# Decoder layer on one core: first unit's loads and key swap at the front, set-up at step 8, and a running sum in PSUM that begins with a copy

**Profile.** The page is one execution under the profiler, slowest core; times in us unless marked ns, Lnnn a source line. Parts: engine busy times, 40 slices in busy tenths (PEclk is TensorE's granted clock), DMA queues, the critical chain, the costliest instruction groups (busy, mean ns, idle before and its releaser), DMA issues. The chain is left out here.

```text
span 2031.6 us, 27706 instructions
## 1 busy us (share of the span) xinstructions
PE 1838.3 (90%) x9556; PEld 909.0 (45%) x9556; DVE 1150.5 (57%) x2619; ACT 1196.9 (59%) x1635; POOL 1007.9 (50%) x1011
## 2 busy tenths in 40 slices
PE   2799999989999889999999989999999999999962
PEld 1544454444644435454454435445464434444441
DVE  3345546655467564736547574755546665566454
ACT  2266756656566765666656665665656665666532
POOL 2055445455544554545635454554554555445633
PEclk8799999999999999999999999998999999999985
DMA  5010000000200000010200000000010000000000
GB/s 152 1 44 20 1 1 1 11 22 11 52 11 1 1 21 1 1 32 1 63 1 11 1 1 21 1 11 22 11 42 1 1 1 22 1 1 1 22 0 11
DMA packets 22876, 32.02 MB, mean 16 GB/s; under 512 B 2576, under 2 KB 16976, under 8 KB 22736
## 3 DMA queue, kind: packets, MB, share of 16 engines
q1 hardware_dynamic: 22736, 30.26, 5.3%
HBM read 13.48 MB, written 4.19 MB: 9 GB/s over the span
## 5 line engine op out<-in xcount | busy, mean ns | idle before, releaser
L1236 ACT ACTIVATE probs<-key_scores 128x1024 f32<-128x1024 f32 x512 | 524.2, 1024 | 524.0 <-PE key_scores L961 401.1
L1791 POOL TENSOR_TENSOR prob_sum<-prob_sum,probs 128x512 f32<-128x512 f32 x384 | 505.5, 1317 | 157.6 <-ACT probs L1236 129.4
L981 PE MATMUL attended<-probs,v_all 128*64 128x512 f32 x2048 | 566.2, 626 | 0.1
L1473 DVE CUSTOM_DVE_ANT_0 relu<-max_scores,relu 128x512 f32<-128x512 f32 x512 | 333.0, 688 | 382.1 <-PE max_scores L929 381.0
L961 PE MATMUL key_scores<-q_high,k_chain 64*128 64x512 f32 x2048 | 464.7, 450 | 38.4 <-ACT probs L1236 37.3
L961 PEld LDWEIGHTS key_scores<-q_high,k_chain 64*128 64x128 f32 x2048 | 194.4, 186 | 487.8 <-issue 239.3
L1220 ACT ACTIVATE relu<-max_scores 128x1024 f32<-128x1024 f32 x256 | 261.2, 1020 | 29.9 <-PE max_scores L929 29.6
L929 PE MATMUL max_scores<-k_max,q_high 64*128 64x512 f32 x1024 | 214.4, 414 | 38.7 <-DVE row_max L1473 37.1
L1787 POOL TENSOR_TENSOR prob_sum<-probs 128x512 f32<-128x512 f32 x64 | 83.2, 1299 | 311.9 <-PE misc L991 239.1
L1489 DVE TENSOR_TENSOR running_sum<-running_sum,probs 128x512 f32<-128x512 f32 x320 | 221.9, 693 | 16.0 <-ACT probs L1236 6.7
L961 PE MATMUL key_scores<-q_low,k_chain 64*128 64x512 f32 x1024 | 205.4, 397 | 0.0
(11 more groups left out here) (426 smaller groups left out, 2164.2 us busy)
## 6 DMA issues: line engine op xcount, KB each, us to landing
k_chain<-k_chain SPq DMA_DIRECT2D x32, 256.0 KB, 3.8
buf_a<-in_x SPq DMA_DIRECT2D x8, 512.0 KB, 5.0
k_max<-k_max SPq DMA_DIRECT2D x16, 256.0 KB, 3.5
x_in<-in_x SPq DMA_DIRECT2D x7, 512.0 KB, 4.0
out_x<-buf_b SPq DMA_DIRECT2D x7, 512.0 KB, 2.9
heads_out<-in_qkv_wT SPq DMA_DIRECT2D x1, 1536.0 KB, 8.3
wo<-in_o_wT SPq DMA_DIRECT2D x1, 1024.0 KB, 13.1
rows_sb<-in_rows SPq DMA_DIRECT2D x1, 646.0 KB, 10.8
```

What stands on the lines that cost most here:

```text
L981: tensor.matmul(attended[head * HD:(head + 1) * HD, :], v_all[:, kt, g * HD:(g + 1) * HD], prob_slot(u, kt, head), start=kt == 0, stop=kt ...
L1236: scalar.activation(probs[(u * KT + kt) % len(probs)][:, :, :], key_scores[:, :, :], ACT.Exp).then_inc(S["exp"])
L1473: vector.tensor_tensor_reduce(out=relu[:, head, :], in0=max_scores[:, head, :], in1=relu[:, head, :], scale=1.0, scalar=-3.4e38, op0=ALU.a ...
L1791: gpsimd.tensor_tensor(prob_sum[1][:, :], prob_sum[1][:, :], probabilities, ALU.add).then_inc(S["prob_sum1"])
```

**Starting point.**

| | before |
|---|---|
| median of three runs | 2030.53 us (2024.03 to 2031.12) |
| profiled execution, its time and span | 2033.37 us, 2031.6 us |
| PE busy | 1838.3 us, 90% |
| DVE, ACT, POOL busy | 1150.5, 1196.9, 1007.9 us |
| key swap of `k_max`, from issue to landing | 3.5 us (median) |
| granted TensorE clock, 30 to 40, 40 to 50, 80 to 90, 100 to 110 us | 0.77, 0.50, 0.50, 1.00 |
| PE busy in 30 to 40, 40 to 50, 50 to 60 us | 0.13, 0.45, 8.98 us |
| set-up's value matmuls, 8 of `misc<-buf_a,buf_b`, four times | 1.09 us each time |
| later additions into `running_sum`, mean | 0.693 us |

**Reference program.**

```python
scale = R_SOFTPLUS_0 / sqrt(D) * softplus(scaling)      # D = 64
xq, xk, xv = split(layernorm(x) @ qkv_w.T + qkv_b)
scores = einsum('bqhd,bkhd->bhqk', xq * scale, repeat(xk, 4))
probs = softmax(scores, axis=-1)
out = einsum('bhqk,bkhd->bqhd', probs, repeat(xv, 4)) @ o_w.T + o_b
# cross attention: K, V from ctx_1024 @ Wkv + bkv, 16 heads of 16
# routed network: sigs from signatures_raw; table rows picked by argmax
```

**Change tried.**

1. The loads of `wo` and those of the set-up stand at the end of the prologue, behind the key swaps, with `wkv` and `ctxT` first. The prologue normalises, transposes and splits both chunks of x before the softplus; the query weights are scaled and split in two parts (256 columns before the key projections, 768 after). Padding and the zeroing of the table stand at the front of GpSimd's work.
2. The swap of `k_max` is a stage of its own, `max_swap`, placed as soon as the second chunk's difference is made; the maxima wait for it alone, the scores for `k_swap`. Each half has a semaphore of its own. This holds for every batch.
3. `setup` begins at step 8 rather than step -14; the value projections of the first half begin at step -3, the key and value projections of the second half at 2 and 6 (before: 0, 4, 8).
4. At kt = 0 VectorE copies the first tile's probabilities to `running_sum`; at kt = 1 it adds to that, where it had added the two SBUF tiles. GpSimd's sum is not changed.

```diff
@@ k_projection
     plan.put("k_split", b, half, c)
     plan.put("k_diff", b, half, c)
+    if c:
+        plan.put("max_swap", b, half)
@@ setup
-    for name in ("wq2", "wout2", "wkv", "ctxT", "mask", "sig", "cw1", "cw2"):
-        plan.put("load", name)
-    plan.put("table_zero")
-    for name in TABLE_PARTS:
-        plan.put("load", name)
-    yield LATE
     yield LATE
     plan.put("bq2")
@@ prologue
-    for name in ("consts", "qkv_w", "columns", "setup_rows", "rows", "wo"):
+    for name in ("consts", "qkv_w", "columns", "setup_rows", "rows"):
         plan.put("load", name)
...
-    first, second = x_prep(plan, 0), x_prep(plan, 1)
-    for generator, pieces in ((first, 4), (second, 2)):
-        for _ in range(pieces):
-            next(generator)
     plan.put("padding")
-    run(first)
+    plan.put("table_zero")
+    plan.put("x_stats", 0)
+    plan.put("x_norm", 0)
+    for c in range(KC):
+        plan.put_in_bank("x_T", 0, c)
+    plan.put("x_stats", 1)
+    for c in range(KC):
+        plan.put("x_split", 0, c)
+    plan.put("x_norm", 1)
     plan.put("split_k")
-    next(second)
-    plan.put("scale_q")
-    run(second)
-    plan.put("split_q")
+    for c in range(KC):
+        plan.put_in_bank("x_T", 1, c)
+        plan.put("x_split", 1, c)
+    plan.put("softplus")
+    plan.put("scale_q", 0)
+    plan.put("split_q", 0)
     for c in range(PER_BATCH):
         run(k_projection(plan, 0, 0, c))
+    plan.put("scale_q", 1)
+    plan.put("split_q", 1)
     plan.put("split_v")
+    for name in ("wkv", "ctxT", "mask", "sig", "wq2", "wout2", "cw1", "cw2", *TABLE_PARTS, "wo"):
+        plan.put("load", name)
@@ work_at_steps
-    for make, half, first in ((v_projection, 0, 0), (k_projection, 1, 4), (v_projection, 1, 8)):
+    for make, half, first in ((v_projection, 0, -3), (k_projection, 1, 2), (v_projection, 1, 6)):
         for c in range(PER_BATCH):
             at_step(first + c, "preps", make, 0, half, c)
-    at_step(-Q_AHEAD, "background", setup)
+    at_step(KT, "background", setup)
@@ attention
-            if kt:
-                plan.put("add", u, kt)
+            plan.put("add" if kt else "begin", *((u, kt) if kt else (u,)))
@@ SP
+            def max_swap(b, half):
+                sp.wait_ge(S["k_diff"], before("k_diff", "k_diff", b, half, 1) + 1)
+                sp.wait_ge(*after("k_full", "k_split", b, half, 1))
+                sp.wait_ge(*after("key_scores", "scores", last_unit(b, half), KT - 1))
+                swap(k_max, half, slice(0, SEQ), signal=f"max_swap{half}")
@@ PE, max_pair
-                pe.wait_ge(*after("k_swap", "k_swap", b, g // 2, 1))
+                pe.wait_ge(*after(f"max_swap{g // 2}", "max_swap", b, g // 2))
@@ DVE
+            def begin(u):
+                dve.wait_ge(*after("exp", "scores", u, 0))
+                dve.wait_ge(*after("prob_sum0", "add", u - 1, KT - 1))
+                vector.tensor_copy(running_sum[:, :], prob_slot(u, 0, 0)).then_inc(S["prob_sum0"])
+
             def add(u, kt):
                 probabilities = prob_slot(u, kt, 0)
                 dve.wait_ge(*after("exp", "scores", u, kt))
-                so_far = running_sum[:, :] if kt > 1 else prob_slot(u, 0, 0)
                 total = running_sum[:, :] if kt < KT - 1 else prob_sum[0][:, :]
...
-                vector.tensor_tensor(total, so_far, probabilities, ALU.add).then_inc(S["prob_sum0"])
+                vector.tensor_tensor(total, running_sum[:, :], probabilities, ALU.add).then_inc(S["prob_sum0"])
```

More of the change, by code:

```diff
@@ L99 @@
     "x_T": {"x_T": 1}, "x_split": {"xT_high": 1, "xT_low": 1},
-    "split_q": {"weights_high": 1, "weights_low": 1}, "split_k": {"weights_high": 1, "weights_low": 1},
+    "scale_q": {"scaled": 1}, "split_q": {"weights_high": 1, "weights_low": 1}, "split_k": {"weights_high": 1, "weights_low": 1},
     "split_v": {"weights_high": 1, "weights_low": 1},
-    "scale_q": {"softplus": 18, "softplus_exp": 1, "softplus_ln": 1},
+    "softplus": {"softplus": 16, "softplus_exp": 1, "softplus_ln": 1},
     "k_proj": {"k_proj": 1}, "k_split": {"k_full": 2}, "k_high": {"k_high": 1}, "k_low": {"k_low": 1},
@@ L108 @@
     "scores": {"key_scores": 2, "exp": 1}, "attend": {"attended": 2}, "raw_out": {"raw_out": 1},
-    "add": {"prob_sum0": 1, "prob_sum1": 1},
+    "begin": {"prob_sum0": 1}, "add": {"prob_sum0": 1, "prob_sum1": 1},
     "sums": {"sums": 1}, "inv": {"ln_sum": 1, "inv_sum": 1}, "heads": {"heads_out": 1},
@@ L150, in signals_of @@
     if stage == "k_swap":
-        return {"k_swap": 16 * (4 if key[2] else 2)}
+        return {f"k_swap{key[1]}": 16 * 2}
+    if stage == "max_swap":
+        return {f"max_swap{key[1]}": 16 * 2}
     if stage in ("residual", "store"):
@@ L623, in after @@
         def after(signal, stage, *key):
-            assert stage in ("load", "load_x", "residual", "store", "k_diff", "k_swap") or signal in SIGNALS[stage], (signal, stage)
+            assert stage in ("load", "load_x", "residual", "store", "k_diff", "k_swap", "max_swap") or signal in SIGNALS[stage], (signal, stage)
             return S[signal], plan.counts.get((signal, stage, *key), (0, 0))[1]
@@ L822, in load @@
                 if name in ("mask", "sig"):
-                    sp.wait_ge(*after("softplus", "scale_q"))
+                    sp.wait_ge(*after("softplus", "softplus"))
                 if name in TABLE_PARTS:
@@ L850, in store, with swap @@
                 sync.dma_start(rows, spaces[j].b[:, :, :]).then_inc(S[f"store{WORKSPACE[j]}"], 16)
+            def swap(buffer, *at, signal):
+                for here, there in ((0, HD), (HD, 0)):
+                    sync.dma_start(buffer[(slice(there, there + HD), 1, *at)].bitcast(F32),
+                                   buffer[(slice(here, here + HD), 0, *at)].bitcast(F32)).then_inc(S[signal], 16)
+            def max_swap(b, half):
[3 more added lines that the diff above has]
+                swap(k_max, half, slice(0, SEQ), signal=f"max_swap{half}")
             def k_swap(b, half, c):
-                cols = slice(c * CH, (c + 1) * CH)
                 sp.wait_ge(*after("k_low", "k_low", b, half, c))
@@ L856, in k_swap @@
                 sp.wait_ge(*after("key_scores", "scores", last_unit(b, half), KT - 1))
[L857 to L864, removed]
+                swap(k_chain, slice(0, 2), half, slice(c * CH, (c + 1) * CH), signal=f"k_swap{half}")
+            stages = {"load": load, "load_x": load_x, "k_swap": k_swap, "max_swap": max_swap, "residual": residual, "store": store}
             for stage, *key in plan.entries:
@@ L918, in q_proj @@
                 pe.wait_ge(*after("xT_low", "x_split", t, KC - 1))
-                pe.wait_ge(*after("weights_low", "split_q"))
+                pe.wait_ge(*after("weights_low", "split_q", p // 2 > 0))
                 three_products(bank("q_proj", u)[:, :], lambda a, kc: wq_hl[:, a, kc, p * P:(p + 1) * P],
@@ L955, in scores @@
                 pe.wait_ge(*after("q_low", "q_split", u))
-                pe.wait_ge(*after("k_swap", "k_swap", b, half, 1))
+                pe.wait_ge(*after(f"k_swap{half}", "k_swap", b, half, 1))
                 for part, q in ((0, high), (0, low), (1, high)):
@@ L1175, in x_split, with softplus @@
                 scalar.activation(xT[t % 3][:, 0, c, :], bank("x_T", t, c)[:, :], ACT.Copy).then_inc(S["xT_high"])
-            def scale_q():
-                softs = before("softplus", "scale_q")
+            def softplus():
+                softs = before("softplus", "softplus")
                 act.wait_ge(S["softplus"], softs + 4)
@@ L1208, in q_split @@
                 act.wait_ge(*after("q_proj", "q_proj", u))
-                act.wait_ge(*after("softplus", "scale_q"))
+                act.wait_ge(*after("softplus", "softplus"))
                 act.wait_ge(*after("key_scores", "scores", u - 3, KT - 1))
@@ L1343, in _ @@
             stages = {
-                "x_norm": x_norm, "norm": norm, "x_split": x_split, "scale_q": scale_q, "k_split": k_split, "k_high": k_high, "q_split": q_split,
+                "x_norm": x_norm, "norm": norm, "x_split": x_split, "softplus": softplus, "k_split": k_split, "k_high": k_high, "q_split": q_split,
                 "max_d": max_d, "max_rows": max_rows, "scores": scores, "raw_out": raw_out_, "inv": inv, "k2T": k2T_, "norm_ev": norm_ev, "q2_ev": q2_ev,
@@ L1386, in x_split, with split_weights @@
                                      xT[t % 3][:, 0, c, :].bitcast(F32), ALU.subtract).then_inc(S["xT_low"])
-            def split_weights(stage, dst, at):
+            def split_weights(dst, at, *stage):
                 src = staged[:, :, at:at + dst.shape[3]]
@@ L1391, in split_weights, with q_columns, scale_q, split_q @@
                 vector.tensor_copy(dst[:, 0], src).then_inc(S["weights_high"])
-                dve.wait_ge(*after("weights_high", stage))
+                dve.wait_ge(*after("weights_high", *stage))
```

(31 more changed lines are left out.)

**Effect.** The edit saved 1.2% of the run time.

| | before | after |
|---|---|---|
| median | 2030.82 us (2024.03 to 2031.93, 4 runs) | 2004.28 us (2002.61 to 2005.51, 4 runs) |
| ratio, 95% interval | | 0.9883 [0.9865, 0.9902] |
| span of the profiled execution | 2031.6 us | 2003.2 us |
| PE busy | 1838.3 us | 1833.0 us |
| mean granted clock | 0.957 | 0.962 |

The changed kernel is 1.2% faster by the ratio, which is 24 us; the two medians of the table lie 26.5 us apart, and differences of a few microseconds between medians are within their spread. 2004.28 us lies within the range given (1982 to 2014), 7 us above the predicted 1997.

What follows compares the result with a forecast made beforehand. The prediction took TensorE, 90% busy, to bound the kernel. From 2030.5 us it subtracted 15 for the start and 18 for the steady state, giving 1997 us, range 1982 to 2014.

Steps and rivals of the forecast that it cites:

- The running sum: Steady state: with the copy, each unit's first addition ends sooner; 37 times 0.56 is 20 us, perhaps 18 net.
- The start: Kernel's start: first maxima near 33.5 rather than 52.91, 19 us gained; with gaps filled and set-up paid, net 15 us.
- they partly fill the gaps between maxima, worth about 3 us: Start: two value projections now before the first scores partly fill gaps between maxima, about 3 us, at a low clock.
- the price of the set-up's VectorE work: Set-up returning at step 8: some 5 us of VectorE work, counted with its matmuls as 6 to 8 us lost.
- the other side: Copy waits for GpSimd, delaying row maxima; set-up stalls second unit's maxima; about 2045 us; slower by over 0.5%: 0.02.

**Why the prediction was right in direction and 7 us too low.**

**Main cause.** The kernel is faster because VectorE's first addition of each unit no longer reads two SBUF tiles beside GpSimd. It took 1.66 us (median), in the changed kernel 0.69. The exponential that refills the buffer waited for it, and TensorE waited for the exponential. With this part alone the kernel took 2011.60 us against 2027.01 (0.9915); with all the rest of the change and not this part, 2022.57 (0.9969). With the copy made but the addition left slow nothing was gained (1.0004). With the instruction at kt = 1 short and no copy, the first tile left out of the sum, the ratio was 0.9900.

**The running sum, predicted 18 us, measured 17.** The price was right; how it was reached was not. The prediction took 0.56 us a unit, 37 times, with GpSimd's own addition as the next limit. In the unit that it read, the next limit was TensorE's scores: the exponential's wait went from 0.89 us for VectorE to 0.51 for the scores, 0.38 us gained. The lead grows by such a step (0.34 to 0.47 us) at eleven units only, 4 us together. The rest comes in a few large steps, and in part through the clock, which the sum had not counted. Between the `raw_out` of unit 3 and that of unit 60, windows of the kernel before and of the kernel after (units count from 0; us, busy us of PE, PEld, DVE, ACT, POOL, granted clock, DMA share, GB/s):

```profile
184.51:1854.19 1669.68, 1585.10 (x8342) 773.38 (x8344) 975.81 (x2168) 1038.79 (x1399) 863.55 (x818) 0.98 0.04 12
```

```profile
177.03:1824.52 1647.49, 1572.86 (x8342) 768.43 (x8344) 964.61 (x2225) 1039.18 (x1399) 848.56 (x818) 0.99 0.04 12
```

22.2 us less. TensorE's idle time is 10.0 us less (84.6 to 74.6), and the same 8342 matmuls are 12.2 us shorter. With the copy alone on the kernel before, the same units took 1646.96 us, 1570.90 of them busy. The large steps show how it comes about. Unit 13, before: the whole unit, the wait for the row maxima in it (a line of the timeline), and the 8 us from there on:

```profile
427.51:459.08 31.57, 29.05 (x162) 15.44 (x164) 22.84 (x51) 15.26 (x20) 13.79 (x15) 0.89 0.00 1
...
452.15 0.79 PE L929 MATMUL max_scores<-k_max,q_high 64*128 64x512 f32 x2 [2.52 <-DVE row_max L1473]
...
452.00:460.00 8.00, 7.85 (x28) 3.07 (x28) 6.15 (x16) 2.89 (x5) 2.44 (x3) 0.58 0.00 0
```

and after:

```profile
418.37:445.96 27.59, 26.09 (x162) 14.49 (x164) 20.81 (x48) 15.26 (x20) 13.51 (x15) 1.00 0.00 1
...
442.01 0.50 PE L941 MATMUL max_scores<-k_max,q_high 64*128 64x512 f32 x2 [1.50 <-DVE row_max L1493]
...
441.00:449.00 8.00, 6.54 (x34) 3.16 (x34) 7.55 (x19) 5.45 (x7) 3.72 (x5) 1.00 0.00 0
```

The same 162 matmuls are done 4.0 us sooner, 3.0 of it busy time. Before, TensorE stood 2.52 us for the row maxima at 452.15, and the granted clock of the 8 us from 452 on was 0.58. After, it stood 1.50 us at that place and the clock stayed at 1.00. That the microsecond made the difference is read from this pair and not tested.

How much of the 17 us is clock is known only roughly. In the stretch from unit 3 to unit 60, each of the five traces with a short addition has 74.6 to 76.1 us of idle time and 1570.9 to 1572.9 us of matmuls; each of the three with the slow one has 83.2 to 84.6 and 1583.0 to 1585.1. But the traced executions of the slow kernels ran at a lower clock than their average. Over all executions the mean granted clock was 0.961 before (12 runs), 0.965 with the copy alone (4 runs) and 0.961 with the copy made and the addition left slow (10 runs). Among 25 executions of the kernel before, 0.01 of clock went with 15 us, so that 0.004 is some 6 us of the 17, an estimate, and the shorter waits are the larger part. And with the copy alone 2.9 us of the traced lead were there before the first short addition ran, because the clock rose sooner in the first unit (0.76 against 0.50 in 82 to 90 us); they are not the addition's doing.

**The start, predicted 15 us with the moved matmuls paid, gave 14, and then lost 7 of them.** The maxima's start was forecast at 33.5 us and came at 33.41, 19.5 us sooner. By the first scores the prediction had 22 us; there were 15.8. The step "they partly fill the gaps between maxima, worth about 3 us" failed: the lead shrank by 3.7 us there and did not grow by 3. In the kernel before, the set-up's matmuls stood between the maxima and TensorE was at the full clock; in the kernel after it had less to do there and was at half (53 to 62.7 us before, 33.4 to 43.1 us after):

```profile
53.00:62.70 9.70, 8.47 (x50) 4.10 (x50) 4.76 (x16) 3.88 (x5) 0.00 (x0) 1.00 0.00 1
```

```profile
33.41:43.13 9.72, 3.61 (x10) 1.34 (x10) 5.56 (x12) 2.05 (x2) 1.39 (x1) 0.52 0.60 174
```

Two maxima took 4.6 us after (35.05 to 39.68) and 3.7 before (52.91 to 56.56), and the two value projections, 5.38 us each at half clock, stood right in front of the maxima at 56.82 and 63.70. The kernel before lost 5.17 us at another place, for row maxima while VectorE worked on the signatures among other things:

```profile
67.91 0.80 PE L929 MATMUL max_scores<-k_max,q_high 64*128 64x512 f32 x2 [5.17 <-DVE row_max L1473]
...
82.43 0.79 PE L961 MATMUL key_scores<-q_high,k_chain 64*128 64x512 f32 x2
```

At the end of unit 1, with the set-up's key and value matmuls made, both kernels had done the same 446 matmuls and the lead was 14.0 us; the prediction had 15 (its 22 less some 7). So the price of the matmuls is within the 14. No run separates the parts of the start (the order of the prologue, the early swap in the first batch, the set-up gone from the front) from each other.

**The step that failed is the price of the set-up's VectorE work.** The prediction put it, "some 5 us", into the 6 to 8 us together with the matmuls, and gave TensorE no wait for it; only its way to the other side had the set-up stall the maxima. That the lead fell by 7 us at unit 2 agrees with the 6 to 8 by chance. VectorE's work on the signatures fell there beside GpSimd's work, held the row maxima, stopped TensorE for 4.41 us and left it at the half clock for about 6. This stall is there without the copy too (again 4.41 us). Taken back to the front, with the matmuls left where they were, the kernel took 1995.84 us (0.9842) and had a lead of 15.7 us at unit 2: the whole loss came back. That two-input VectorE operations slow down beside GpSimd was known to the prediction for the addition (0.69 to 1.66 us); it was not applied to the small ones that the change moves (0.19 to 0.29 us became 1.20 to 1.33).

In sum, everything but the running sum gave 6 us in the medians where 15 were forecast, and the running sum 17 where 18 were. That is 10 us short, where the two totals, 1997 and 2004, differ by 7; the intervals of the single parts are 3 to 4 us either way.

**The other side, 2045 us,** needed a copy that waits for GpSimd. It does not: all 64 copies from SBUF to PSUM took 673 to 696 ns. The stalled maxima came, and cost 7 us.

**The early swap in later batches** was given no gain, rightly: with the later batches' swap put back to its old place, the ratio was 0.9873 against 0.9883.

**The skill and the trace.** The Trainium skill, "SBUF — State Buffer", section "Who interferes with whom", says that a VectorE instruction with two SBUF inputs contends with a GpSimd instruction that reads SBUF; its section "Summary: rules for kernel authors" says that the one that starts second waits until the first has finished. The trace agrees: the 1.66 us addition began 0.18 us after GpSimd's and ended 0.56 us after it, and with one input in PSUM it took 0.69. The Trainium skill, "VectorE: DVE Perf Modes", section "Why PSUM operands drop a tier", states that the mode that uses both SBUF read ports is closed to an operation with a PSUM operand and that fp32 then runs in the plain mode. The copies agree, 0.69 us and never stretched.

**What to carry to other kernels.**

When VectorE and GpSimd both work on SBUF, look at the spread of one VectorE operation's duration (695 to 1797 ns here), and give it one operand in PSUM where a buffer's release hangs on it; the copy that this took cost nothing measurable on VectorE, busy 57% of the span (1.0004 with the copy and no use of it). When work is moved out of an idle prologue, price every engine's part of it at the speed it has in the place it goes to: a signature addition of 0.29 us became 1.33 us, and that work cost 7 us of the 14 won. A lead taken unit by unit shows at once which part of a change paid and which took back. Before a difference between two traces is put down to a mechanism, look whether it begins ahead of it (3 us of the copy's lead did), and at the clock of all executions, not of the traced one alone.

**What the runs showed of the hardware that was not expected.**

- Stalls of a few microseconds cost TensorE twice here. After 4.41 us of standing still the granted clock was 0.50 for the next 6 us. In one unit, a stall of 2.52 us was followed by a clock of 0.58 over 8 us, and with one of 1.50 us at the same place it stayed at 1.00. Between units 3 and 60 the same matmuls took 12.2 us less in the traced execution with the shorter waits.
- Matmuls moved away from between short waits left a lower clock behind: between the first maxima the granted clock was 1.00 with the set-up's matmuls there (53 to 62.7 us) and 0.52 without them (33.4 to 43.1 us).
- A small VectorE operation on two SBUF tiles takes about a microsecond more beside a GpSimd instruction of 1.3 us: 0.19 us (128x16) and 0.29 us (128x128) became 1.20 and 1.33. GpSimd pays too: behind a VectorE addition that ended 0.48 us after its start, its own took 1.61 us where 1.28 is its median.
- The copy of 128x512 fp32 from SBUF to PSUM takes 0.69 us, as long as an addition with one operand in PSUM; beside a GpSimd addition (from 127.06 us) the one at 127.69 took 0.70.
